# A conditioner's second weight stored block by block, and its small inputs packed in one DRAM tensor

## The chip, the cores and the metric

The kernel runs on the 8 cores of one Trainium2 chip. Each core takes 16 of the 128 sequences and runs the same program with its own copy of the weights; the cores exchange nothing. The metric is the device time of the slowest core, in microseconds (us).

## The reference, cut to what matters

Two layers are computed one after the other on `x` (128 sequences of 64 tokens, 256 features, float32) with one condition vector of 256 features per sequence.

```python
# layer 0: a token mixer of rank 8 whose factors are made from the condition
h = gelu(layernorm(cond, ln_g, ln_b) @ W1 + b1)        # W1: 256 x 256
w = h @ W2 + b2                                        # W2: 256 x 8192, float32, 8 MB
a1, bb1, a2, bb2 = split(w, 4)                         # each 256 x 8 per sequence
y = einsum('btr,bdr->btd', einsum('btd,bdr->btr', x, a1), bb1)
y = gelu(y)
x = einsum('btr,bdr->btd', einsum('btd,bdr->btr', y, a2), bb2) + x
# layer 1: a transformer block; norm1, norm2 are followed by a scale and shift from cond
h = film(rmsnorm(x, norm1_w), cond, film1_w, film1_b)
x = x + softmax(Q @ K.T / 16) @ V @ proj_w + proj_b    # Q, K, V from h
h = film(rmsnorm(x, norm2_w), cond, film2_w, film2_b)
x = x + gelu(h @ mlp_w1 + mlp_b1) @ mlp_w2 + mlp_b2
```

## The kernel before, in words

All loads are issued by SyncE (SP) on one DMA queue, in the order of the program, most of them without any wait: the program counts on them to land in about that order. Engines wait for a load by its semaphore.

The **conditioner** comes first. `cond` (16 x 256) is normalised on VectorE and ScalarE (L585 to L590). The vectors (biases, gains) arrive as 36 rows of 128 numbers in `vec_rows`; TensorE turns them (L818) and VectorE copies them out as columns, `vec_cols` (L593). Then TensorE turns the normalised condition (L821), VectorE scales it into `ln_t` (L597), TensorE multiplies by W1, `w1c_sb` (L838), and ScalarE makes the hidden vectors `hid` with Gelu (L426).

The **factors** come next. W2 is loaded in 16 blocks of 512 KB, one for each factor `m` (four of them), half of the hidden dimension `k` (two) and parity of the rank `odd` (two), at L350 into the tile `stream`. A block is 128 partitions of 4 KB. `factor(m, k, odd)` waits for its block and does four small products (L886). Between the factors stand the uses of them: `a_transpose` (L899), `to_rank` (L912, which needs `x`), `order_b` (L921), `from_rank` (L929) for the first mixer, then the same for the second. The second `order_b` stands right behind the last block, `factor(3, 1, 1)`.

The **rest** is layer 1: film products (L943), fused attention weights (L847), keys, values, scores, attention, and the MLP, whose products are done three times each on a high and a low part (L811 to L813). Its weights are loaded behind W2 on the same queue.

The order of everything is written by hand, engine by engine; nothing is scheduled. In the profile `cond_w` is the name of both `cond_w1` and `cond_w2` (numbers are left out), `cond_b` is `cond_b2`, and `b_sb` of the rows at L831 is the tile `b2_sb`.

Of the kernel before, what the change touches and what calls it, by code (L numbers as in the profile page):

```python
# [26 lines left out]
NCORES = 8  # L27
P = 128
D = 256
KT = D // P  # L30
R = 8
T = 64
B = 16
# [14 lines left out]
VECTORS = {"ln_g": KT, "ln_b": KT, "b1": KT, "q_b": KT, "k_b": KT, "v_b": KT, "proj_b": KT, "norm1_w": KT,  # L48
           "norm2_w": KT, "mlp_b2": KT, "film1_b": 2 * KT, "film2_b": 2 * KT, "mlp_b1": HT}
NV = sum(VECTORS.values())  # L50


def build_program(nc):
    def dram(name, shape, kind="ExternalInput"):
        return nc.dram_tensor(name, shape, F32, kind=kind).ap()

    cond_d = dram("cond", [B, D])
    condt_d = dram("cond_t", [P, KT, 2 * B])
    vec_d = dram("vectors", [NV, P])
    w1c_d = dram("cond_w1", [P, KT, D])  # L60
    b2_d = dram("cond_b2", [R, 4, D])
    w2c_d = dram("cond_w2", [4, KT, P, 2, R // 2, D])
    qk_d = dram("qk_t", [P, 2, KT, D])
    vp_d = dram("v_t_proj", [P, 2, KT, D])
    film_d = [dram(f"film{f}", [P, KT, 2 * D]) for f in range(2)]
# [6 lines left out]
    with ctx:  # L72
        def sb(name, shape, dt=F32):
            return ctx.enter_context(nc.sbuf_tensor(name, shape, dt))

        def sem(name):
            return ctx.enter_context(nc.semaphore(name))
# [4 lines left out]
        def w2c_sb(m):  # L82
            return stream[:, m, :].rearrange("p (k o g d) -> p k o g d", k=KT, o=2, g=R // 2)
# [23 lines left out]
        mean_var = sb("mean_var", [B, 2])  # L107
        cond_ln = sb("cond_ln", [B, 1])
        cond_rstd = sb("cond_rstd", [B, 1])
        cond_t = sb("cond_t_sb", [P, KT, 2 * B])  # L110
        ln_t = sb("ln_t", [P, KT, B])

        hid = sb("hid", [P, KT, 2, 2 * B])
        vec_rows = sb("vec_rows", [NV, P])
        vec_cols = sb("vec_cols", [P, NV])
        w1c_sb = sb("w1c_sb", [P, KT, D])
        b2_sb = sb("b2_sb", [R, 4, D])
        qk_sb = sb("qk_sb", [P, 2, KT, D])
        vp_in_sb = sb("vp_in_sb", [P, 2, KT, D])
# [4 lines left out]
        x_t = sb("x_sb", [P, NCH, KT, C])  # L124

        ident = sb("ident", [P, P])
# [65 lines left out]
        ps_q = [ctx.enter_context(nc.psum_tensor(f"ps_q{n}", [P, BANK], F32)) for n in range(UR)]  # L192
# [2 lines left out]
            return ps[:, n * C:(n + 1) * C]  # L195

        g_ps, vp_ps = ps_q[2], ps_q[3]
        vec_ps = ps_q[0][:, 0:NV]
        bias_rows_ps = ps_q[0][0:3 * P // 4, 0:D]
        bias_ps = ps_q[0][:, D:D + KT * 3 * P // 4].rearrange("p (k b) -> p k b", k=KT)  # L200
        const_ps = ps_q[0][:, NV:NV + 1]
        turned_ps = [ps[:, 0:D] for ps in (ps_c[NCH - 1], ps_c[0])]
# [12 lines left out]


        cond_in = sem("cond_in")
        condt_in = sem("condt_in")
        vec_in = sem("vec_in")
        w1c_in = sem("w1c_in")  # L220
        b2_in = sem("b2_in")
        qk_in = sem("qk_in")
        vp_in = sem("vp_in")
# [1 line left out]
        w2c_in = [[[sem(f"w2c_in{m}_{k}_{odd}") for odd in range(2)] for k in range(KT)] for m in range(4)]  # L225
# [7 lines left out]
        sel_made = sem("sel_made")  # L233
        order_made = sem("order_made")
        own_made = sem("own_made")
        vec_turned = sem("vec_turned")
        vec_done = sem("vec_done")
        derived = sem("derived")
        cond_step = sem("cond_step")
        cond_lnexp = sem("cond_lnexp")  # L240
# [103 lines left out]
        @block.sync  # L344
        def _(sp):
            sp.dma_start(cond_sb[:, :], cond_d).then_inc(cond_in, 16)
            for m in range(4):
                for k in range(KT):
                    for odd in range(2):
                        sp.dma_start(w2c_sb(m)[:, k, odd], w2c_d[m, k, :, odd]).then_inc(w2c_in[m][k][odd], 16)  # L350
                        if (m, k, odd) == (0, 0, 0):
                            sp.dma_start(vec_rows[:, :], vec_d).then_inc(vec_in, 16)
                            sp.dma_start(w1c_sb[:, :, :], w1c_d).then_inc(w1c_in, 16)
                        if (m, k, odd) == (0, 0, 1):
                            sp.dma_start(b2_sb[:, :, :], b2_d).then_inc(b2_in, 16)
                if m == 0:
                    sp.dma_start(x_t[:, :, :, :], x_d).then_inc(x_in, 16)
            sp.dma_start(cond_t[:, :, :], condt_d).then_inc(condt_in, 16)
            sp.dma_start(film_raw[0][:, :, :], film_d[0]).then_inc(film_in[0], 16)
            sp.dma_start(qk_sb[:, :, :, :], qk_d).then_inc(qk_in, 16)  # L360
            sp.dma_start(vp_in_sb[:, :, :, :], vp_d).then_inc(vp_in, 16)
            sp.wait_ge(factor_mm, 1)
            sp.dma_start(w1_raw, w1_d).then_inc(w1_in, 16)
            sp.dma_start(film_raw[1][:, :, :], film_d[1]).then_inc(film_in[1], 16)
            sp.dma_start(w2_raw, w2_d).then_inc(w2_in, 16)
            for p in range(NP):
                for d in range(KT):
                    sp.wait_ge(out_done, KT * p + d + 1)
                    sp.dma_start(out_d[p, d], out_sb[p][d]).then_inc(out_stored, 16)
            sp.wait_ge(out_stored, 16 * NP * KT)  # L370
# [212 lines left out]
        def _(dve):  # L583
# [5 lines left out]
            dve.wait_ge(cond_step, 2)  # L589
            dve.tensor_scalar(cond_n[:, :], cond_sb[:, :], mean_var[:, 0:1], cond_rstd[:, :], ALU.subtract,  # L590
                              ALU.mult).then_inc(cond_step, 1)
            dve.wait_ge(vec_turned, 1)
            dve.tensor_copy(vec_cols[:, :], vec_ps).then_inc(vec_done, 1)  # L593
            dve.wait_ge(vec_done, 1)
            dve.wait_ge(cond_turned, 1)
            for k in range(KT):
                dve.tensor_scalar(ln_t[:, k, :], cond_ps[:, k * B:(k + 1) * B], cols["ln_g"][:, k:k + 1],  # L597
# [210 lines left out]
        def _(pe):  # L808
# [5 lines left out]


            pe.wait_ge(ident_made, 1)
            pe.wait_ge(vec_in, 16)
            pe.transpose(vec_ps, vec_rows[:, :], ident[0:NV, 0:NV]).then_inc(vec_turned, 1)  # L818
            pe.wait_ge(cond_step, 3)
            for k in range(KT):  # L820
                last = pe.transpose(cond_ps[:, k * B:(k + 1) * B], cond_n[:, k * P:(k + 1) * P], ident[0:B, 0:B])  # L821
# [10 lines left out]


            pe.wait_ge(ln_done, KT)
            pe.wait_ge(w1c_in, 16)
            for j in range(KT):
                for k in range(KT):
                    last = pe.matmul(hidden_ps[:, j * B:(j + 1) * B], w1c_sb[:, k, j * P:(j + 1) * P], ln_t[:, k, :],  # L838
# [94 lines left out]
            def film_products(f):  # L933

                pe.wait_ge(film_in[f], 16)
                if f == 0:
                    pe.wait_ge(condt_in, 16)
                    pe.wait_ge(hid_done, 2 * KT)
                else:
                    pe.wait_ge(x1_done, NCH)  # L940
                for k in range(KT):
                    for j in range(2 * KT):
                        last = pe.matmul(film_rows_ps[f][2 * B * j:2 * B * (j + 1), :], cond_t[:, k, :],  # L943
                                         film_raw[f][:, k, j * P:(j + 1) * P], start=(k == 0), stop=(k == KT - 1))
                last.then_inc(film_mm[f], 1)
# [123 lines left out]
            factor(3, 1, 1)  # L1069
            order_b(1)  # L1070
            film_products(0)
            from_rank(1)
            film_transpose(0)
            score_weights()
            value_weights()
            mean_square(0, 0)
            bias_products()
            film_products(1)
            bias_transpose()
            mean_square(0, 1)  # L1080
# [93 lines left out]
```

## Time and profile before

| what | us |
|---|---|
| median of 3 runs | 131.54 (130.75 to 131.64) |
| the profiled execution | 131.92 |
| its span on the slowest core (cores 1 and 2) | 130.1 |
| its span on the fastest core (cores 3 and 4) | 124.9 |
| TensorE busy in the span (core 2) | 104.6 |
| ScalarE busy, VectorE busy | 58.0, 57.2 |

The profile has one execution of all eight cores; if no core is named, a row is of core 2, one of the two slowest. The span runs from a core's first to its last instruction. A granted clock of 1.00 is full speed of TensorE. The DMA share is the mean busy share of the core's 16 DMA engines, and GB/s is what they moved. The chain of waits goes back from the last instruction, at each step to what released it.

### The profile page before, as it was taken

The numbers are of one execution on the slowest core, as the hardware profiler recorded it, in microseconds if no ns is written. First come the engines' busy times: TensorE is split into PE (matmuls) and PEld (weight loads), VectorE is DVE, ScalarE is ACT, GpSimd is POOL, SyncE is SP. The second block draws the span as 40 slices with busy tenths as digits, with TensorE's granted clock in tenths as the row PEclk, the third lists the DMA queues.
The fourth block names the chain that finished last, engine by engine and source line by source line (L and its number), as shares of the span: only waits on it lengthen the run. The fifth ranks groups of instructions, "written<-read, shape, count | busy, mean of one in ns | idle before, by whom it ended". The sixth has DMA issues, their size and how long they took to land.

```text
span 130.1 us, 1860 instructions; the slowest of 8 cores (124.9 to 130.1 us)
## 1 busy us (share of the span) xinstructions
PE 104.6 (80%) x687; PEld 76.4 (59%) x687; DVE 57.2 (44%) x136; ACT 58.0 (45%) x124; POOL 11.9 (9%) x26
## 2 busy tenths in 40 slices
PE   0018978259439899799999948999999999999990
PEld 0018524015114486588779827888888888888870
DVE  1116002000001286997838599267674418533352
ACT  4402010013340246788675878499997222222300
POOL 6000000000000339000004200500000000000000
PEclk9999999986955999999999997799999999999999
DMA  1999999999999994000000000000000004000004
GB/s 16 118 285 309 373 271 326 173 337 302 258 347 330 335 349 174 10 3 5 3 0 0 0 5 0 0 0 0 0 0 5 0 0 161 0 0 3 0 0 161
DMA packets 4280, 15.15 MB, mean 116 GB/s; under 512 B 628, under 2 KB 680, under 8 KB 3888
## 3 DMA queue, kind: packets, MB, share of 16 engines
q1 hardware_dynamic: 4272, 15.04, 38.0%
q8 instruction: 5, 0.08, 0.2%
q14 instruction: 3, 0.02, 0.1%
HBM read 13.99 MB, written 1.05 MB: 116 GB/s over the span
## 4 chain that ended last, share of the span: by engine, by line
PE 62%; DMA 20%; SPq 8%; DVE 5%; issue 2%; ACT 1%
DMA stream<-cond_w 20%; SPq L350 6%; PE ps_q L813 6%; PE ps_q L812 6%; PE ps_q L811 6%; PE ps_q L979 6%; PE ps_c L963 6%; PE ps_c L813 5%; PE ps_c L812 5%; PE ps_c L811 5%; PE ps_c L1004 3%; PE ps_q L847 3%; PE ps_q L886 2%; PE ps_c L956 2%; PE ps_c L989 2%; DVE stream L666 2%
## 5 line engine op out<-in xcount | busy, mean ns | idle before, releaser
L512 ACT ACTIVATE x_sb<-ps_q,vec_cols 128x512 f32<-128x512 f32 x16 | 11.1, 694 | 17.0 <-PE ps_q L813 17.0
L886 PE MATMUL ps_q<-stream,hid 128*32 128x256 f32 x128 | 12.0, 500 | 7.3 <-DMA stream<-cond_w 7.3
L811 PE MATMUL ps_q<-h_hi,w_hi 128*128 128x512 f32 x32 | 13.1, 409 | 0.0
L813 PE MATMUL ps_q<-h_lo,w_hi 128*128 128x512 f32 x32 | 12.7, 398 | 0.0
L722 DVE TENSOR_TENSOR gelu_lo<-x_sb,gelu_hi 128x512 fp32r<-128x512 f32 x16 | 11.0, 690 | 3.9 <-ACT x_sb L512 3.1
L812 PE MATMUL ps_q<-h_hi,w_lo 128*128 128x512 f32 x32 | 12.7, 397 | 0.0
L812 PE MATMUL ps_c<-gelu_hi,w_lo 128*128 128x512 f32 x32 | 12.5, 389 | 0.0
L813 PE MATMUL ps_c<-gelu_lo,w_hi 128*128 128x512 f32 x32 | 12.5, 389 | 0.0
L811 PE MATMUL ps_c<-gelu_hi,w_hi 128*128 128x512 f32 x32 | 12.4, 389 | 0.0
L886 PEld LDWEIGHTS ps_q<-stream,hid 128*32 128x32 f32 x128 | 3.9, 133 | 13.3 <-DMA stream<-cond_w 9.7
L401 POOL TENSOR_TENSOR stream<-stream,film_sb 128x512 f32<-128x512 f32 x8 | 8.7, 1104 | 30.9 <-DVE stream L712 27.6
L625 DVE COPY a_sb<-ps_c 128x256 f32<-128x256 f32 x2 | 0.8, 425 | 22.3 <-PE ps_c L899 22.3
L963 PE MATMUL ps_c<-stream,g_sb 128*128 128x256 f32 x32 | 7.7, 385 | 0.9 <-DVE stream L669 0.9
L979 PE MATMUL ps_q<-vp_sb,stream 128*128 128x257 f32 x32 | 7.8, 386 | 0.0
L719 DVE CAST gelu_hi<-x_sb 128x512 fp32r<-128x512 f32 x8 | 3.4, 426 | 9.1 <-ACT x_sb L512 9.1
L818 PE MATMUL ps_q<-ident,vec_rows 36*128 36x36 f32 x1 | 0.3, 288 | 8.9 <-DMA vec_rows<-vectors 8.9
L811 PEld LDWEIGHTS ps_q<-h_hi,w_hi 128*128 128x128 f32 x32 | 6.3, 197 | 1.3
L963 PEld LDWEIGHTS ps_c<-stream,g_sb 128*128 128x128 f32 x32 | 5.8, 190 | 2.0 <-issue 1.2
L812 PEld LDWEIGHTS ps_q<-h_hi,w_lo 128*128 128x128 f32 x32 | 6.2, 194 | 1.3
L813 PEld LDWEIGHTS ps_q<-h_lo,w_hi 128*128 128x128 f32 x32 | 6.2, 192 | 1.3
L812 PEld LDWEIGHTS ps_c<-gelu_hi,w_lo 128*128 128x128 f32 x32 | 6.0, 188 | 1.3
L811 PEld LDWEIGHTS ps_c<-gelu_hi,w_hi 128*128 128x128 f32 x32 | 6.0, 188 | 1.3
(125 smaller groups left out, 176.4 us busy)
## 6 DMA issues: line engine op xcount, KB each, us to landing
stream<-cond_w SPq DMA_DIRECT2D x16, 512.0 KB, 18.4
stream<-mlp_w SPq DMA_DIRECT2D x2, 1024.0 KB, 21.2
x_sb<-x_t SPq DMA_DIRECT2D x1, 1024.0 KB, 12.5
film_raw<-film SPq DMA_DIRECT2D x2, 512.0 KB, 22.0
out_t<-gz SPq DMA_DIRECT2D x4, 256.0 KB, 2.0
qk_sb<-qk_t SPq DMA_DIRECT2D x1, 512.0 KB, 21.4
vp_in_sb<-v_t_proj SPq DMA_DIRECT2D x1, 512.0 KB, 21.0
w1c_sb<-cond_w SPq DMA_DIRECT2D x1, 256.0 KB, 7.4
```

The costliest lines, as they stand in the source:

```text
L350: sp.dma_start(w2c_sb(m)[:, k, odd], w2c_d[m, k, :, odd]).then_inc(w2c_in[m][k][odd], 16)
L401: pool.tensor_tensor(per_seq(to), per_seq(x1[c]), of_film(f, 0, c), ALU.mult).then_inc(gain_done[f], 1)
L512: act.activation(gelu_f[:, n % UR, :], u_slot[n % UR][:, :], ACT.Gelu, bias=cols["mlp_b1"][:, j:j + 1]).then_inc(gelu_done, 1)
L722: dve.tensor_tensor(gelu_lo[:, n % UR, :], gelu_f[:, n % UR, :], f32(gelu_hi[:, n % UR, :]), ALU.subtract).then_inc(gelu_lo_done, 1)
L811: pe.matmul(outp, w_hi, r_hi, start=start, stop=False)
L812: pe.matmul(outp, w_lo, r_hi, start=False, stop=False)
L813: return pe.matmul(outp, w_hi, r_lo, start=False, stop=stop)
L847: last = pe.matmul(half(ps, d), lhs[:, j, d * P:(d + 1) * P], rhs[:, j, :], start=(j == 0), stop=(j == KT - 1))
L886: last = pe.matmul(factor_ps[m][32 * g:32 * g + 32, :], hid[:, k, odd, :], w2c_sb(m)[:, k, odd, g, :], start=False, stop=ends)
L963: last = pe.matmul(half(ps_c[c], e), g_sb[:, k, e * P:(e + 1) * P], h1[c][:, k, :], start=(k == 0), stop=(k == KT - 1))
L979: last = pe.matmul(v_ps[c][j], h1[c][:, k, j * P:(j + 1) * P], vp_sb[:, k, :], start=(k == 0), stop=(k == KT - 1))
L1004: last = pe.matmul(ps_c[c][:, d * C + j * P:d * C + (j + 1) * P], v_sb[c][:, j, d * P:(d + 1) * P], pt_sb[c][:, j, :], start=True, stop=True)
```

## The change

W2 is stored with the parity `odd` ahead of the partition, so that the 512 KB of a block lie in one piece in DRAM: row p of a block follows row p-1 directly. Before, the rows of a block were 4 KB pieces, 8 KB apart, and the other parity's rows lay between them. What lands in SBUF is the same.

The separate small tensors `cond`, `cond_t`, `vectors`, `cond_w1` and `cond_b2` become one DRAM tensor `cond_head` of each core, read by three loads: `cond` (16 x 256), a head of 128 rows of 612 numbers (512 of W1, 36 of the vectors, now stored as columns, 64 of the transposed condition), and `b2`. The three loads stand ahead of all blocks of W2. `w1c_sb`, `vec_cols` and `cond_t` become views of the tile `head_sb`; the turn of the vectors (L818) and its copy (L593) fall away, and so do two semaphores between them.

```diff
-    cond_d = dram("cond", [B, D])
-    condt_d = dram("cond_t", [P, KT, 2 * B])
-    vec_d = dram("vectors", [NV, P])
-    w1c_d = dram("cond_w1", [P, KT, D])
-    b2_d = dram("cond_b2", [R, 4, D])
-    w2c_d = dram("cond_w2", [4, KT, P, 2, R // 2, D])
+    head_d = dram("cond_head", [P * HEAD + B * D + R * 4 * D])
+    rows_d = head_d[0:P * HEAD].rearrange("(p n) -> p n", p=P)
+    cond_d = head_d[P * HEAD:P * HEAD + B * D].rearrange("(b d) -> b d", b=B)
+    b2_d = head_d[P * HEAD + B * D:].rearrange("(r m d) -> r m d", r=R, m=4)
+    w2c_d = dram("cond_w2", [4, KT, 2, P, R // 2, D])
...
+        head_sb = sb("head_sb", [P, HEAD])
+        w1c_sb = head_sb[:, 0:KT * D].rearrange("p (k d) -> p k d", k=KT)
+        vec_cols = head_sb[:, KT * D:KT * D + NV]
+        cond_t = head_sb[:, KT * D + NV:].rearrange("p (k b) -> p k b", k=KT)
...
             sp.dma_start(cond_sb[:, :], cond_d).then_inc(cond_in, 16)
+            sp.dma_start(head_sb[:, :], rows_d).then_inc(head_in, 16)
+            sp.dma_start(b2_sb[:, :, :], b2_d).then_inc(b2_in, 16)
             for m in range(4):
                 for k in range(KT):
                     for odd in range(2):
-                        sp.dma_start(w2c_sb(m)[:, k, odd], w2c_d[m, k, :, odd]).then_inc(w2c_in[m][k][odd], 16)
-                        if (m, k, odd) == (0, 0, 0):
-                            sp.dma_start(vec_rows[:, :], vec_d).then_inc(vec_in, 16)
-                            sp.dma_start(w1c_sb[:, :, :], w1c_d).then_inc(w1c_in, 16)
-                        if (m, k, odd) == (0, 0, 1):
-                            sp.dma_start(b2_sb[:, :, :], b2_d).then_inc(b2_in, 16)
+                        sp.dma_start(w2c_sb(m)[:, k, odd], w2c_d[m, k, odd]).then_inc(w2c_in[m][k][odd], 16)
                 if m == 0:
                     sp.dma_start(x_t[:, :, :, :], x_d).then_inc(x_in, 16)
-            sp.dma_start(cond_t[:, :, :], condt_d).then_inc(condt_in, 16)
...
-            dve.wait_ge(vec_turned, 1)
-            dve.tensor_copy(vec_cols[:, :], vec_ps).then_inc(vec_done, 1)
-            dve.wait_ge(vec_done, 1)
+            dve.wait_ge(head_in, 16)
             dve.wait_ge(cond_turned, 1)
...
             pe.wait_ge(ident_made, 1)
-            pe.wait_ge(vec_in, 16)
-            pe.transpose(vec_ps, vec_rows[:, :], ident[0:NV, 0:NV]).then_inc(vec_turned, 1)
...
             pe.wait_ge(ln_done, KT)
-            pe.wait_ge(w1c_in, 16)
+            pe.wait_ge(head_in, 16)
...
                 if f == 0:
-                    pe.wait_ge(condt_in, 16)
                     pe.wait_ge(hid_done, 2 * KT)
...
-        "cond_w2": np.ascontiguousarray(np.asarray(L0_cond_W2).reshape(KT, P, 4, D, R // 2, 2).transpose(2, 0, 1, 5, 4, 3)),
+        "cond_w2": np.ascontiguousarray(np.asarray(L0_cond_W2).reshape(KT, P, 4, D, R // 2, 2).transpose(2, 0, 5, 1, 4, 3)),
```

On SP's queue, from the first load to the fused weights', the loads stood like this before (`film_raw` is a film weight, `qk_sb` and `vp_in_sb` the attention's weights):

```order
L346 DMA cond_sb<-cond 16x256
L350 DMA stream<-cond_w 128x1024
L352 DMA vec_rows<-vectors 36x128
L353 DMA w1c_sb<-cond_w 128x512
L350 DMA stream<-cond_w 128x1024
L355 DMA b_sb<-cond_b 8x1024
L350 DMA stream<-cond_w 128x1024 x2
L357 DMA x_sb<-x_t 128x2048
L350 DMA stream<-cond_w 128x1024 x12
L358 DMA cond_t_sb<-cond_t 128x64
L359 DMA film_raw<-film 128x1024
L360 DMA qk_sb<-qk_t 128x1024
```

And so they stand in the changed kernel:

```order
L341 DMA cond_sb<-cond_head 16x256
L342 DMA head_sb<-cond_head 128x612
L343 DMA b_sb<-cond_head 8x1024
L347 DMA stream<-cond_w 128x1024 x4
L349 DMA x_sb<-x_t 128x2048
L347 DMA stream<-cond_w 128x1024 x12
L350 DMA film_raw<-film 128x1024
L351 DMA qk_sb<-qk_t 128x1024
```

The 16 blocks keep their order and their place about `x`; the head and `b2` are now ahead of the first block, and nothing stands between the last block and the film weight.

On TensorE, from its start to the first use of a factor, stood before:

```order
L818 MATMUL ps_q<-ident,vec_rows 128x36
L821 MATMUL ps_q<-ident,cond_n 128x16 x2
L838 MATMUL ps_q<-ln_t,w1c_sb 128x16 x4
L831 MATMUL ps_q<-b_sb,sel 128x256 x2
L1046 MATMUL ps_q<-vec_cols,qb_rep 128x1 x2
L886 MATMUL ps_q<-stream,hid 32x256 x16
L899 MATMUL ps_c<-chunk_order,a_rows 128x128 x2
```

And now:

```order
L808 MATMUL ps_q<-ident,cond_n 128x16 x2
L825 MATMUL ps_q<-ln_t,head_sb 128x16 x4
L818 MATMUL ps_q<-b_sb,sel 128x256 x2
L1032 MATMUL ps_q<-head_sb,qb_rep 128x1 x2
L873 MATMUL ps_q<-stream,hid 32x256 x16
L886 MATMUL ps_c<-chunk_order,a_rows 128x128 x2
```

The turn of the vectors is gone from the front, and the product with W1 now waits for the head; all that follows stands as before.

## Rows read from the trace of the kernel before

**Rows 1.** The cores: span in us, mean granted clock of TensorE.

```profile
core 0: 125.4 us, clock 0.959
core 1: 130.1 us, clock 0.934
core 2: 130.1 us, clock 0.948
core 3: 124.9 us, clock 0.973
```

**Rows 2.** The page, part 4: the chain that ended last, shares by engine.

```profile
PE 62%; DMA 20%; SPq 8%; DVE 5%; issue 2%; ACT 1%
```

**Rows 3.** The chain in order of time, core 2: start us, us, what.

```profile
12.05 25.71 DMA stream<-cond_w
37.80 1.08 PE ps_q L886 x8
...
43.60 0.70 PE ps_c L921 x2
```

**Rows 4.** TensorE's timeline, core 2: start us, us, what, [idle before <-releaser].

```profile
8.88 0.29 PE L818 MATMUL ps_q<-ident,vec_rows 36*128 36x36 f32 x1 [8.88 <-DMA vec_rows<-vectors]
...
10.16 1.89 PE L838 MATMUL ps_q<-ln_t,w1c_sb 128*128 128x16 f32 x8 [0.66 <-DVE ln_t L597]
...
14.92 3.49 PE L886 MATMUL ps_q<-stream,hid 128*32 128x256 f32 x32
...
25.18 0.64 PE L886 MATMUL ps_q<-stream,hid 128*32 128x256 f32 x8 [2.17 <-DMA stream<-cond_w]
```

**Rows 5.** TensorE's waits, core 2: us in total, times, longest.

```profile
PE ps_q L886 <- DMA stream<-cond_w: 7.3, 4, 2.3
```

**Rows 6.** TensorE's timelines of cores 0, 1 and 3, in this order: the second order_b.

```profile
38.92 0.70 PE L921 MATMUL ps_c<-b_rows,chunk_order 128*128 128x256 f32 x2 [0.50 <-ACT b_rows L440]
43.50 0.70 PE L921 MATMUL ps_c<-b_rows,chunk_order 128*128 128x256 f32 x2 [0.51 <-ACT b_rows L440]
38.08 0.70 PE L921 MATMUL ps_c<-b_rows,chunk_order 128*128 128x256 f32 x2 [0.50 <-ACT b_rows L440]
```

**Rows 7.** Core 2 by stretch: engines' busy us, granted clock, DMA share, GB/s.

```profile
2.50:7.50 5.00, 0.00 (x0) 0.00 (x0) 0.84 (x3) 1.78 (x3) 0.42 (x3) 1.00 0.86 109
...
12.50:17.50 5.00, 5.00 (x35) 2.79 (x37) 0.16 (x1) 0.42 (x3) 0.00 (x0) 1.00 1.02 340
17.50:27.50 10.00, 5.81 (x66) 2.23 (x58) 0.85 (x2) 1.15 (x3) 0.00 (x0) 1.00 0.99 270
27.50:32.50 5.00, 4.23 (x41) 1.88 (x41) 0.00 (x0) 1.09 (x3) 0.00 (x0) 0.66 1.03 324
32.50:35.00 2.50, 0.92 (x10) 0.44 (x10) 0.00 (x0) 0.98 (x2) 0.00 (x0) 1.00 0.93 240
...
42.50:47.50 5.00, 4.50 (x54) 2.98 (x51) 1.95 (x8) 1.40 (x3) 1.07 (x4) 1.00 0.99 342
```

**Rows 8.** The same stretches of core 3.

```profile
2.50:7.50 5.00, 0.00 (x0) 0.00 (x0) 0.99 (x3) 1.78 (x3) 0.41 (x3) 1.00 0.84 211
...
12.50:17.50 5.00, 5.00 (x38) 2.31 (x37) 0.16 (x1) 0.00 (x0) 0.00 (x0) 1.00 1.03 370
17.50:27.50 10.00, 8.48 (x66) 3.21 (x62) 0.85 (x2) 0.93 (x3) 0.00 (x0) 1.00 0.98 286
27.50:32.50 5.00, 4.04 (x58) 1.75 (x50) 0.00 (x0) 3.56 (x7) 0.00 (x0) 1.00 1.04 377
32.50:35.00 2.50, 2.22 (x25) 0.99 (x22) 0.42 (x1) 0.39 (x1) 0.00 (x0) 0.67 0.97 340
...
42.50:47.50 5.00, 3.55 (x38) 2.26 (x36) 3.83 (x7) 2.97 (x6) 3.89 (x4) 1.00 0.75 261
```

**Rows 9.** Where x falls: SP's issue (chain), and its landing (page, part 6).

```profile
4.95 0.74 SPq L357
x_sb<-x_t SPq DMA_DIRECT2D x1, 1024.0 KB, 12.5
```

More of the change, by code:

```diff
@@ L50 @@
 NV = sum(VECTORS.values())
+HEAD = KT * D + NV + 2 * KT * B
 def build_program(nc):
@@ L109, in build_program @@
         cond_rstd = sb("cond_rstd", [B, 1])
-        cond_t = sb("cond_t_sb", [P, KT, 2 * B])
         ln_t = sb("ln_t", [P, KT, B])
         hid = sb("hid", [P, KT, 2, 2 * B])
-        vec_rows = sb("vec_rows", [NV, P])
-        vec_cols = sb("vec_cols", [P, NV])
-        w1c_sb = sb("w1c_sb", [P, KT, D])
+        head_sb = sb("head_sb", [P, HEAD])
+        w1c_sb = head_sb[:, 0:KT * D].rearrange("p (k d) -> p k d", k=KT)
+        vec_cols = head_sb[:, KT * D:KT * D + NV]
+        cond_t = head_sb[:, KT * D + NV:].rearrange("p (k b) -> p k b", k=KT)
         b2_sb = sb("b2_sb", [R, 4, D])
@@ L197, in build_program @@
         g_ps, vp_ps = ps_q[2], ps_q[3]
-        vec_ps = ps_q[0][:, 0:NV]
         bias_rows_ps = ps_q[0][0:3 * P // 4, 0:D]
@@ L217, in build_program @@
         cond_in = sem("cond_in")
-        condt_in = sem("condt_in")
-        vec_in = sem("vec_in")
-        w1c_in = sem("w1c_in")
+        head_in = sem("head_in")
         b2_in = sem("b2_in")
@@ L235, in build_program @@
         own_made = sem("own_made")
-        vec_turned = sem("vec_turned")
-        vec_done = sem("vec_done")
         derived = sem("derived")
@@ L1146 @@
     shared = {
-        "vectors": np.concatenate([np.asarray(vectors[n]).reshape(-1, P) for n in VECTORS]),
-        "cond_w1": by_partition(L0_cond_W1),
-        "cond_b2": np.ascontiguousarray(np.asarray(L0_cond_b2).reshape(4, D, R).transpose(2, 0, 1)),
-        "cond_w2": np.ascontiguousarray(np.asarray(L0_cond_W2).reshape(KT, P, 4, D, R // 2, 2).transpose(2, 0, 1, 5, 4, 3)),
+        "cond_w2": np.ascontiguousarray(np.asarray(L0_cond_W2).reshape(KT, P, 4, D, R // 2, 2).transpose(2, 0, 5, 1, 4, 3)),
         "qk_t": np.ascontiguousarray(np.stack([by_partition(np.asarray(w).T) for w in (L1_cond_q_w, L1_cond_k_w)], axis=1)),
@@ L1162, with head @@
     cond_t = np.concatenate([cond_t, cond_t], axis=3)
-    in_maps = [{**shared, "x_t": np.ascontiguousarray(x_t[n]), "cond": np.ascontiguousarray(cond[n]),
-                "cond_t": np.ascontiguousarray(cond_t[n])} for n in range(NCORES)]
+    vector_cols = np.concatenate([np.asarray(vectors[n]).reshape(-1, P) for n in VECTORS]).T
+    w1c = by_partition(L0_cond_W1).reshape(P, KT * D)
+    b2 = np.asarray(L0_cond_b2).reshape(4, D, R).transpose(2, 0, 1)
+    def head(n):
+        rows = np.concatenate([w1c, vector_cols, cond_t[n].reshape(P, -1)], axis=1)
+        return np.concatenate([rows.ravel(), cond[n].ravel(), b2.ravel()])
+    in_maps = [{**shared, "x_t": np.ascontiguousarray(x_t[n]), "cond_head": head(n)} for n in range(NCORES)]
     nc = bacc.Bacc("TRN2", target_bir_lowering=False, num_devices=1)
```

## Prediction, made before the changed kernel had run

> **What bounds the kernel now.** I read the cores first, since the time is the slowest core's. Cores 1 and 2 need 130.1 us, cores 0 and 3 some 5 us less, at clocks that differ by 2 to 4% [rows 1]. The chain of waits then says where core 2's time lies: 62% on TensorE, 20% on DMA [rows 2], and this DMA part is one piece, a block of W2 issued by 12.05 us that releases TensorE at 37.80 [rows 3]. Of what follows, the second `order_b` is the landmark: it stands right behind the last block. It starts at 43.60 on core 2 [rows 3], and at 38.92, 43.50 and 38.08 on cores 0, 1 and 3 [rows 6]. Taken from the spans [rows 1] this leaves 130.1 - 43.60 = 86.5, 125.4 - 38.92 = 86.5, 130.1 - 43.50 = 86.6 and 124.9 - 38.08 = 86.8 us. So the tail costs every core the same, and **the time is 86.6 us plus the moment at which the slowest core has all of W2**. That the two cores of this trace differ by 5 us is a difference of their loads alone.
>
> Up to there TensorE waits for the blocks: 7.3 us in four waits on core 2 [rows 5], the first at 25.18 for 2.17 us [rows 4]. The DMA engines are busy all the time (shares of 0.93 to 1.03 from 12.5 us on), yet their rate goes up and down, and on neighbouring cores together. I add cores 2 and 3, stretch by stretch [rows 7, 8]:
>
> 2.5 to 7.5 us: 109 + 211 = 320 GB/s. 12.5 to 17.5: 340 + 370 = 710. 17.5 to 27.5: 270 + 286 = 556. 27.5 to 32.5: 324 + 377 = 701. 32.5 to 35: 240 + 340 = 580. 42.5 to 47.5: 342 + 261 = 603, but with core 3's engines busy only 0.75 of the time; at a full share its 261 would be 348, and the sum 690.
>
> Some 700 GB/s is what the pair gets when all goes well. Below it lie the opening and two dips, 17.5 to 27.5 and 32.5 to 35. In both dips the two cores read W2, 4 KB pieces at a step of 8 KB. The stretch at 710 holds much of `x` on core 2 (issued at 4.95, landed 12.5 us later, at 17.5 [rows 9]), and the one at 690 film, attention and MLP weights: tensors that lie in DRAM in one piece.
>
> **The change, part by part.**
>
> *W2 in one piece per block.* Count, order and size of the blocks stay (16 of 512 KB, rows of 4 KB), so SP issues the same 16 loads for them. Only the addresses change. If the step of 8 KB is what makes the dips, they go: 10 us x (1 - 556/701) = 2.07 us, and 2.5 us x (1 - 580/701) = 0.43 us, together **-2.5 us**. One bound is no gain at all: the stretch 27.5 to 32.5 reads the same strided W2 on both cores at 701 GB/s, so the stride does not always hurt. The other is the dips and the opening's loss together, 5 us x (1 - 320/701) = 2.7 us, so -5.2 us. I take -2.5: the dips are nearest in kind to what the change touches, while the opening also holds a small tensor in one piece (W1) and starts with the first large packets, which speaks for a start-up that no layout mends.
>
> The Trainium skill speaks here against the change. Its page "DMA: Bandwidth & Descriptors", section "Latency and other measured facts", reports loss for a power-of-two row pitch from 512 KiB on, and lists tiles in one piece as a remedy. A pitch of 8 KB is far from that; by that rule the layout gains 0, and the time is that of the first rival below. No run shown here tells the two apart.
>
> *The small loads packed.* Ahead of the last block stand, before, `cond` 16, vectors 18, W1 256 and `b2` 32 KB; now also `cond_t`, 32 KB, which stood behind it. At core 2's 340 GB/s [rows 7] that is 32/340, **+0.1 us**. Four small loads become one: three completions fewer on the queue, which I set at nothing, as the engines work through the following block meanwhile (bounds 0 and -0.7 us, what SP's issue of one load takes [rows 9]).
>
> *The conditioner starts sooner.* Before, TensorE sits until 8.88 us for the vectors, which queue behind the first block [rows 4]; the product with W1 starts at 10.16 and the first factor at 14.92. By then core 2 had moved 5 us x 109 GB/s = 545 KB and a bit more. The head and `cond` are 322 KB, 3.0 us at that rate, so the head lands near 5.5 us (between 5.0, all at the faster core's rate, and 8.9, no gain). The chain from there to the first factor stays as it is less the turn of the vectors, so the factors could start some 3.4 us sooner. **I cost this at 0**: TensorE waits 2.17 us for a block at 25.18 anyway, and 7.3 us in all; it would wait longer. The cover is needed, though: if blocks land 2.5 us sooner, the 2.17 us of slack are gone, and the sooner start is what keeps TensorE from becoming the next to be late.
>
> *The turn of the vectors, its copy, two semaphores.* 0.29 us of TensorE and less of VectorE, both inside the same cover: 0.
>
> Sum: -2.5 + 0.1 = -2.4 us on the slow core. From the profiled execution's 131.92 that is 129.5. That execution lies 0.4 above the median of the runs shown, 131.54, which is the one to be compared with: **129.1 us**.
>
> **The rivals.**
>
> *The dips are not the stride's doing (no change).* They could come from the two cores of a pair asking one memory together, or from the addresses W2 has as a whole. For it: 701 GB/s in the middle of W2; both layouts move rows of 4 KB. The same bytes at the same rates give 131.54 + 0.1, less a little from the completions: 131.5 us, 130.4 to 132.6.
>
> The Trainium skill, page "HBM Reference", section "Specifications (TRN2)", gives 716 GB/s for the two cores of a memory domain. The good stretches (701 and 710) agree with that; it does not explain the dips, and it says that nothing beyond the mending of dips and opening is to be had from a layout.
>
> *A new dip (slower).* Before, two cores that are one block apart read the two parities, pieces at different places of their two copies. With blocks in one piece, and both cores starting with the same head, a pair may walk through the same addresses of its two copies in step, as it does at the start, where the sum is 320. For it: the opening, when both are at the same place, is the worst stretch; against it: in 42.5 to 47.5 the blocks in one piece run at 690. Its price is one more dip of the size of 17.5 to 27.5, +2.07 us: 133.6 us. It decides once the pair's sum over all of W2 falls under the 556 of that dip for over 10 us.
>
> *The opening goes too (much faster).* If the first block's 8 KB step makes the slow opening, the whole -5.2 us is won, and the slow core ends about where the fast ones do now: 131.54 - 5.2 + 0.1 = 126.4 us. Against it: the tail of 86.6 us stays, and core 3, with twice core 2's rate in the opening, shows that the pair shares badly whatever is read.
>
> **How the numbers follow.** The forecast has 0.45, no change 0.27, the new dip 0.15, the opening 0.13. The forecast's own range is 127.7 (half of the opening's loss won too) to 130.3 (half of the dips). A change of under 1%, 1.3 us, can hardly be told from none. Faster by more: 0.40 of the 0.45, the 0.13, and 0.02 of no change, 0.55. Slower by more: 0.13 of the new dip and 0.05 of no change, 0.18. Within 1%: the rest, 0.27. For 8 in 10 the range leaves out the outer part of the fastest case and the outer half of the slowest: 126.2 to 133.2.
>
> **What would show it.** Right: the pair's sum stays above 650 GB/s from 12.5 us until the last block, core 2's second `order_b` starts at 41.2 and not 43.6, and the tail behind it is still 86.6 us. The head lands near 5.5 us, the first factor starts before 12 us, and the waits of L886 (now L873) for blocks grow in sum although the time falls. Wrong: dips of 10 us under 560 that remain (no change); a sum under 560 for longer (slower); an opening above 500 GB/s (much faster). The forecast would also fail if the tail did not keep its length, through a lower clock behind longer waits.

## The result

The changed kernel takes 126.72 us (median of 4 runs, 125.68 to 128.06), the kernel before in the same measurement 131.31 (130.75 to 131.64): a ratio of 0.963, 95% interval 0.955 to 0.971, 4.6 us less. That is inside the range, but nearly twice the 2.4 us that were forecast.

The rows of the changed kernel below are those of a second measurement of it (126.59 us, called `e10` further down), since the execution profiled first was the slowest of the four (128.06 us). In some executions the cores of a die run at a lower granted clock and the time is some per cent longer: the ratios and times below leave these out, and I also give a **die time**, the longest core of a die whose four cores all kept a mean clock of 0.925 or more, as a median. For before it is 128.5 to 128.9 us; the whole time lies 2 to 2.5 us above it.

The cores of the changed kernel: span, and mean granted clock of TensorE.

```profile
core 0: 123.1 us, clock 0.929
core 1: 123.4 us, clock 0.928
core 2: 123.1 us, clock 0.986
core 3: 124.4 us, clock 0.973
core 4: 121.9 us, clock 1.000
core 5: 124.8 us, clock 0.972
core 6: 121.4 us, clock 0.984
core 7: 123.8 us, clock 0.944
```

The spread of some 5 us between the neighbours 0 and 1, 2 and 3 [rows 1] is down to 0.3 and 1.3 us; 4 and 5 still differ by 2.9. The landmark, the second `order_b`, now L908, is close together on all eight (35.78 to 37.94 us). TensorE's timelines of cores 0 to 3, in this order:

```profile
36.81 0.70 PE L908 MATMUL ps_c<-b_rows,chunk_order 128*128 128x256 f32 x2 [0.50 <-ACT b_rows L431]
37.94 0.70 PE L908 MATMUL ps_c<-b_rows,chunk_order 128*128 128x256 f32 x2 [0.50 <-ACT b_rows L431]
36.48 0.70 PE L908 MATMUL ps_c<-b_rows,chunk_order 128*128 128x256 f32 x2 [0.51 <-ACT b_rows L431]
36.61 0.70 PE L908 MATMUL ps_c<-b_rows,chunk_order 128*128 128x256 f32 x2 [0.50 <-ACT b_rows L431]
```

Against [rows 3, 6] cores 1 and 2 gained 5.6 and 7.1 us, cores 0 and 3 only 2.1 and 1.5. The loads by stretch, core 2 and then core 3, with the columns of [rows 7] (the last is GB/s):

```profile
2.50:7.50 5.00, 2.62 (x11) 2.50 (x12) 3.07 (x16) 2.05 (x5) 0.41 (x3) 1.00 0.86 213
7.50:12.50 5.00, 5.00 (x32) 2.55 (x31) 0.16 (x1) 0.50 (x4) 0.00 (x0) 1.00 1.04 341
12.50:17.50 5.00, 3.20 (x26) 1.17 (x26) 0.42 (x1) 0.38 (x1) 0.00 (x0) 1.00 0.98 320
17.50:27.50 10.00, 9.27 (x64) 3.55 (x60) 0.42 (x1) 0.77 (x2) 0.00 (x0) 1.00 0.99 333
27.50:32.50 5.00, 4.22 (x52) 1.43 (x50) 0.42 (x1) 3.73 (x6) 0.00 (x0) 1.00 1.02 360
32.50:35.00 2.50, 1.72 (x32) 0.64 (x24) 0.42 (x1) 0.00 (x0) 0.00 (x0) 1.00 1.00 306
```

```profile
2.50:7.50 5.00, 2.50 (x11) 2.39 (x12) 3.17 (x16) 1.94 (x4) 0.41 (x3) 1.00 0.85 215
...
17.50:27.50 10.00, 9.19 (x83) 3.22 (x75) 0.42 (x1) 1.44 (x4) 0.00 (x0) 1.00 1.01 325
...
32.50:35.00 2.50, 1.88 (x32) 0.68 (x24) 0.42 (x1) 0.00 (x0) 0.00 (x0) 1.00 1.04 331
```

The two dips of the pair are gone (556 to 658, 580 to 637 GB/s). The other pairs agree: in the long dip the four had 535 to 569 GB/s before and have 658 to 674 now. The opening is better too (320 to 428), and these two cores now have equal shares of it (cores 0 and 1 have 260 and 211). On core 2, up to 35 us, this is, each as rate difference times length: dips (333 - 270) x 10 + (306 - 240) x 2.5 = 795 KB, opening (213 - 109) x 5 + (341 - 315) x 5 = 650 KB, the other two stretches (320 - 340) x 5 + (360 - 324) x 5 = 80 KB. The 315 is before's rate in this row:

```profile
7.50:12.50 5.00, 2.96 (x12) 2.74 (x13) 2.38 (x14) 0.35 (x3) 0.00 (x0) 1.00 0.99 315
```

At the 338 GB/s that core 2 had behind the dips before (the row of 37.80 to 43.60, below), 2.35 + 1.9 + 0.25 = 4.5 of the 7.1 us. The other late cores of before, 1, 5 and 6, worked out the same way, gained 3.4 to 5.2 us of bytes, of 5.6 to 6.7 us at their landmarks.

The chain of waits of the changed kernel, from its slowest core, 5: shares, then pieces (start us, us, what).

```profile
PE 58%; DMA 29%; SPq 6%; ACT 2%; DVE 2%; issue 1%
```

```profile
7.63 15.26 DMA stream<-cond_w
...
25.29 20.51 DMA film_raw<-film
45.85 0.82 PE ps_c L929 x16
```

W2's last blocks are no longer in the chain: a film weight, behind W2 on the queue, now releases TensorE at 45.85. TensorE's timeline and its waits on core 5 show the price:

```profile
36.30 0.70 PE L908 MATMUL ps_c<-b_rows,chunk_order 128*128 128x256 f32 x2 [0.50 <-ACT b_rows L431]
...
45.85 0.82 PE L929 MATMUL ps_c<-film_raw,head_sb 128*32 128x128 f32 x16 [2.06 <-DMA film_raw<-film]
```

```profile
PE ps_c L929 <- DMA film_raw<-film: 2.1, 1, 2.1
...
PE ps_q L873 <- DMA stream<-cond_w: 1.3, 3, 0.7
```

### The profile page after: what moved, and what is told of

The parts are those of the page before. It is cut to its first block, busy times and chain, and to the rows that moved or that the text cites. A ratio compares the mean times of both kernels' runs of the same rounds, so it can differ in the third digit from the quotient of the medians.

```text
span 126.3 us, 1855 instructions; the slowest of 8 cores (121.7 to 126.3 us)
## 1 busy us (share of the span) xinstructions
PE 109.0 (86%) x686; PEld 77.6 (61%) x686; DVE 57.3 (45%) x135; ACT 57.9 (46%) x124; POOL 11.9 (9%) x26
## 3 DMA queue, kind: packets, MB, share of 16 engines
HBM read 13.99 MB, written 1.05 MB: 119 GB/s over the span
## 4 chain that ended last, share of the span: by engine, by line
PE 57%; DMA 30%; SPq 5%; DVE 4%; issue 1%; ACT 0%
DMA film_raw<-film 17%; DMA stream<-cond_w 13%; PE ps_c L949 7%; PE ps_q L801 6%; PE ps_q L800 6%; PE ps_q L802 6%; PE ps_q L965 6%; PE ps_c L802 6%; PE ps_c L801 6%; PE ps_c L800 6%; PE ps_c L990 3%; SPq L347 3%; PE ps_c L942 2%; PE ps_c L975 2%; DVE gz L720 1%
## 5 line engine op out<-in xcount | busy, mean ns | idle before, releaser
L503 ACT ACTIVATE x_sb<-ps_q,head_sb 128x512 f32<-128x512 f32 x16 | 11.1, 695 | 17.0 <-PE ps_q L802 17.0
L873 PE MATMUL ps_q<-stream,hid 128*32 128x256 f32 x128 | 13.9, 550 | 2.5 <-DMA stream<-cond_w 2.4
L801 PE MATMUL ps_c<-gelu_hi,w_lo 128*128 128x512 f32 x32 | 12.5, 389 | 0.0
L802 PE MATMUL ps_c<-gelu_lo,w_hi 128*128 128x512 f32 x32 | 12.5, 389 | 0.0
L949 PE MATMUL ps_c<-stream,g_sb 128*128 128x256 f32 x32 | 9.1, 436 | 0.0
L949 PEld LDWEIGHTS ps_c<-stream,g_sb 128*128 128x128 f32 x32 | 6.7, 215 | 1.1
L802 PEld LDWEIGHTS ps_c<-gelu_lo,w_hi 128*128 128x128 f32 x32 | 6.0, 188 | 1.2
```

The lines of the kernel that those rows point to most:

```text
L503: act.activation(gelu_f[:, n % UR, :], u_slot[n % UR][:, :], ACT.Gelu, bias=cols["mlp_b1"][:, j:j + 1]).then_inc(gelu_done, 1)
L801: pe.matmul(outp, w_lo, r_hi, start=False, stop=False)
L802: return pe.matmul(outp, w_hi, r_lo, start=False, stop=stop)
L873: last = pe.matmul(factor_ps[m][32 * g:32 * g + 32, :], hid[:, k, odd, :], w2c_sb(m)[:, k, odd, g, :], start=False, stop=ends)
L949: last = pe.matmul(half(ps_c[c], e), g_sb[:, k, e * P:(e + 1) * P], h1[c][:, k, :], start=(k == 0), stop=(k == KT - 1))
```

## The experiments

All start from the kernel before unless said. The first table has what the loads did: GB/s of cores 2 and 3 together in each kernel's profiled execution, worked out as in [rows 7, 8], and the die time ("none" where no die kept its clock). "Changed" is `e10`.

| kernel | W2's rows of 4 KB in DRAM | 2.5-7.5 | 7.5-12.5 | 12.5-17.5 | 17.5-27.5 | 27.5-32.5 | 32.5-35 | die time |
|---|---|---|---|---|---|---|---|---|
| before | step 8 KB | 320 | 646 | 710 | 556 | 701 | 580 | 128.7 |
| changed | one piece | 428 | 665 | 652 | 658 | 723 | 637 | 124.4 |
| e1 | one piece | 455 | 649 | 659 | 670 | 693 | 648 | 123.7 |
| e2 | step 8 KB, with the head | 347 | 659 | 676 | 581 | 745 | 567 | 129.8 |
| e3 | step 16 KB | 334 | 697 | 684 | 571 | 669 | 605 | 128.65 |
| e4 | step 8.5 KB | 497 | 545 | 641 | 668 | 621 | 646 | 126.4 |
| e5 | one piece, then step 8 KB | 472 | 646 | 583 | 673 | 572 | 643 | 126.45 |
| e6 | step 8 KB, then one piece | 459 | 606 | 645 | 676 | 688 | 619 | 125.6 |
| e7 | step 8 KB, both parities read at once | 518 | 623 | 646 | 668 | 704 | 637 | 124.8 |
| e9 | one piece, neighbours 64 KB apart | 470 | 475 | 537 | 509 | 536 | 546 | none |
| e12 | 16 KB read, 16 KB left out | 436 | 640 | 663 | 669 | 698 | 569 | 124.8 |
| e13 | step 64 KB | 523 | 560 | 609 | 650 | 626 | 634 | 125.85 |

**The two halves of the change.** `e1` has only the layout, `e2` only the head, packed and early:

```diff
-    w2c_d = dram("cond_w2", [4, KT, P, 2, R // 2, D])
+    w2c_d = dram("cond_w2", [4, KT, 2, P, R // 2, D])
...
-                        sp.dma_start(w2c_sb(m)[:, k, odd], w2c_d[m, k, :, odd]).then_inc(w2c_in[m][k][odd], 16)
+                        sp.dma_start(w2c_sb(m)[:, k, odd], w2c_d[m, k, odd]).then_inc(w2c_in[m][k][odd], 16)
```

`e2` is the changed kernel with these lines the other way round.

> The kernel before with W2 alone stored block by block; the small loads, their order and the turn of the vectors stay as they were. Layout theory: the dips and most of the slow opening go, all cores have W2 by 36 to 37 us, and the time is 126 to 128 us; TensorE, which starts on the factors only at about 14.9 us, may be late by up to 1 us where it was covered before. Head theory (the order of the first loads makes the opening, and the opening makes the lag of one core of each pair): time 130 to 132 us, dips at 17.5 to 27.5 us stay.

> The changed kernel with W2 stored as before (rows of a block 8 KB apart); head, order of loads and columns as in the change. Layout theory: 130.5 to 132 us, the pair's sum falls under 600 GB/s in 17.5 to 27.5 us again and one core of each pair has its last block some 4 us after the other; TensorE starts the factors before 11 us and waits the longer for blocks. Head theory: 126 to 128 us.

`e1`: ratio 0.967 (0.955 to 0.978), 125.5 to 126.5 us. `e2`: 131.6 and 131.7, no gain. Core 2 by stretch, `e1` and then `e2`:

```profile
2.50:7.50 5.00, 0.61 (x3) 0.47 (x3) 2.83 (x14) 1.78 (x3) 0.41 (x3) 1.00 0.96 218
17.50:27.50 10.00, 6.96 (x84) 2.78 (x84) 0.55 (x2) 2.07 (x5) 0.00 (x0) 1.00 1.00 335
```

```profile
2.50:7.50 5.00, 2.66 (x11) 2.55 (x12) 3.02 (x16) 2.09 (x5) 0.42 (x3) 1.00 0.90 196
17.50:27.50 10.00, 7.87 (x50) 2.00 (x40) 0.42 (x1) 0.38 (x1) 0.00 (x0) 1.00 0.96 302
```

The layout alone is the whole gain, and it mends the opening as well: 455 GB/s for the pair in `e1`, 347 in `e2`, although `e2` starts with a tensor in one piece.

`e10` is the changed kernel and `e11` is `e1`, once more beside each other, to price the head on top of the layout:

> The changed kernel once more, beside the one with blocks alone on the same chip. If the packed head and the sooner conditioner are worth nothing (cover: TensorE waits for blocks): the two within 0.5 us of each other, 126 to 127 us. If they are the next bound after the loads, as the prediction held for gains above 2.2 us: this one 0.5 to 2 us faster.

> The kernel before with W2 alone stored block by block, once more. Worth of the head nothing: within 0.5 us of the changed kernel, 125.8 to 127 us. Head needed as cover: 127 to 128.5 us.

Die times 124.4 and 123.4, single times 126.59 and 128.2 against 127.07. The sooner conditioner and the packing are worth nothing that this shows, within some 1 us.

**Which part of W2.** `e5` has only the first factor's four blocks in one piece, `e6` all but these:

```diff
+    w2a_d = dram("cond_w2a", [KT, 2, P, R // 2, D])
+    w2b_d = dram("cond_w2b", [3, KT, P, 2, R // 2, D])
...
+                        sp.dma_start(w2c_sb(m)[:, k, odd], w2a_d[k, odd] if m == 0 else w2b_d[m - 1, k, :, odd]).then_inc(w2c_in[m][k][odd], 16)
```

> The kernel before with the first factor's four blocks in one piece each, in a tensor of their own, and the other twelve with rows 8 KB apart as before. If the opening is a start-up that no layout mends (the prediction's step): opening as before, 320 GB/s for a pair, time 130 to 132 us. If the layout makes the opening: about 450 GB/s for a pair in 2.5 to 7.5 us, the two cores of a pair level at x, and the dips at 17.5 to 27.5 us stay; of the gain of 4.5 us some 1.5 to 2.5 us, time 128.5 to 130 us. If the dips are only an echo of the lag that the opening leaves: the dips go too, 126 to 127.5 us.

> The counterpart: the first factor's four blocks with rows 8 KB apart, the other twelve in one piece each. If layout acts block by block: the slow opening stays (320 GB/s), no dips after x, time 127.5 to 129 us, and with the run of the first factor the two gains add up to about 4.5 us. If the opening makes the dips: dips stay, 130 to 132 us.

`e5`: 129.2 us (one run); `e6`: 126.81 and 128.29. Each has a part of the gain. In `e5` the dips did not stay: they moved to other stretches (583 and 572, and much the same on the other pairs). In `e6`, whose first blocks are strided as before, no dip is left after 12.5 us; its opening is 459 on this pair but 358 on cores 6 and 7, shared 118 and 240, nearly as before. So a dip belongs to no fixed stretch of time, and the opening follows the first blocks only in part. That what was loaded before decides is a guess: `e5`'s blocks also lie in another tensor, at other addresses.

**The step, or the holes.** `e3` steps 16 KB, `e4` 8.5 KB (128 numbers of padding behind each pair of rows), `e13` 64 KB; `e12` reads four rows in one piece and leaves four out; `e7` keeps before's tensor and reads both parities of a block pair in one load of 1 MB, in order of address:

```diff
+    w2c_d = dram("cond_w2", [4, P, KT, 2, R // 2, D])             # e3, read as w2c_d[m, :, k, odd]
+    w2c_d = dram("cond_w2", [4, KT, P, R * D + W2_PAD])           # e4, W2_PAD = 128
+    w2c_d = dram("cond_w2", [P, 4, KT, 2, R // 2, D])             # e13, read as w2c_d[:, m, k, odd]
+    w2c_d = dram("cond_w2", [4, KT, P // 4, 2, 4, R * D // 2])    # e12, read as w2c_d[m, k, :, odd]
+                    sp.dma_start(w2c_sb(m)[:, k], w2c_d[m, k]).then_inc(w2c_in[m][k][0], 16)    # e7
```

> The kernel before with the four blocks of one factor interleaved row by row in W2, so that the rows of a block are 16 KB apart and not 8 KB. If the rate falls with the pitch because every load then touches a smaller part of the memory at a time: slower than before, 134 to 145 us, with deeper dips. If it only matters that rows do not follow one another: the same as before, 130 to 132.5 us. If the pitch is nothing and the dips come from elsewhere: the same too, with the dips at the same places.

> The kernel before with 512 bytes of padding behind each 8 KB row of W2: the rows of a block are 8.5 KB apart, still not in one piece. If the loss comes from the power of two in the step (many rows falling on the same part of the memory): the dips go, 126 to 128 us. If it comes from rows not lying in one piece: the same as before, 130 to 132.5 us.

> The kernel before with its W2 unchanged in DRAM (parities row by row), but both parities of a half loaded by one load of 1 MB, rows of 8 KB that follow one another: eight loads and not sixteen, and a product waits for twice as much. If reading every other 4 KB is what lowers the rate: no dips, the pair above 640 GB/s, W2 in by 36 to 37 us, 126 to 128.5 us (the coarser waits may cost up to 1.5 us). If the data's place in DRAM is what matters and not the order of reading: dips as before, 131 to 133 us.

> The kernel before with the two parities interleaved in W2 by groups of four rows and not by single rows: a load reads 16 KB, skips 16 KB, and so on. If the rate depends on rows that lie next to each other in DRAM along a load, as the run with rows dealt out says: most of the gain is there, 126 to 128.5 us, no dips. If any hole in the stretch that a load reads makes the dips: 130 to 132 us, dips as before.

> The kernel before with all 16 blocks interleaved row by row in W2: rows of a block 64 KB apart, as neighbouring rows are in the run with rows dealt out, but without other rows of the same load between them. If the step of 64 KB makes that run slow: as slow, 136 to 143 us, the pair at 480 to 550 GB/s throughout. If the cause there is that many DMA engines read next to each other at once: like the steps of 8 and 16 KB, 130 to 132 us with the two dips.

`e3`: ratio 1.002 (0.995 to 1.009), dips in the same stretches as before. `e4` has only its die time, which keeps about half of the gain; its slow stretch behind the opening is now 7.5 to 12.5 us (545). `e7`: ratio 0.968 (0.955 to 0.981), so where the data lies in DRAM is not the cause, only what is read one after the other, or in one load: its loads are 1 MB, with rows of 8 KB. `e12` too has only its die time, 124.8, against 123.7 and 123.4 of `e1` and `e11`: holes as such cost 1 us or nothing. `e13`: 127.61 (one run) and die time 125.85, faster than both expectations; 7.5 to 12.5 us is slow here too (560). Its step is the largest, so the loss does not grow with the step.

**Is a block in one piece enough?** `e9` stores each block in one 512 KB piece, but deals the rows so that neighbours in the order of reading lie 64 KB apart:

```diff
+    w2c_d = dram("cond_w2", [4, KT, 2, 8, 16, R * D // 2])
...
+                        sp.dma_start(w2c_sb(m)[:, k, odd].rearrange("p g d -> p (g d)"), w2c_d[m, k, odd].rearrange("b a n -> a b n")).then_inc(w2c_in[m][k][odd], 16)
```

> The kernel before with W2 stored block by block, but the 128 rows of a block dealt out inside it: row p = 8 a + b lies at place 16 b + a, so that a load reads all of one 512 KB piece, while rows that follow one another in SBUF lie 64 KB apart in DRAM. If the loss comes from rows that do not follow one another (as the run with 16 KB between rows, which was no slower than 8 KB, could mean): dips and slow opening return, 130 to 132 us. If what counts is that one load covers its stretch of DRAM without holes: no dips, the pair above 600 GB/s after 7.5 us, 125.5 to 127.5 us, as with the blocks alone.

137.86 us in the fastest of five runs, slower than both expectations. Core 2 and core 3 in the stretch of the long dip:

```profile
17.50:27.50 10.00, 6.17 (x52) 1.79 (x52) 0.85 (x2) 0.15 (x1) 0.00 (x0) 0.67 1.03 269
```

```profile
17.50:27.50 10.00, 5.41 (x42) 1.60 (x42) 0.85 (x2) 0.00 (x0) 0.00 (x0) 0.64 1.03 240
```

The engines are as busy as ever (1.03), at 509 GB/s for the pair. So one piece alone is not enough: with neighbours in the order of reading 64 KB apart inside it, the pair loses more than with any step. The step of 64 KB alone does not explain it either: `e13` has it too, and 650.

**The film weight.** `e8` is the changed kernel with the second film weight's load further forward on SP's queue, ahead of the first MLP weight and of SP's wait for the first factor:

```diff
+            sp.dma_start(film_raw[1][:, :, :], film_d[1]).then_inc(film_in[1], 16)
...
-            sp.dma_start(film_raw[1][:, :, :], film_d[1]).then_inc(film_in[1], 16)
```

> The changed kernel with the second film weight loaded ahead of the first MLP weight, where it stood behind it. The wait for this weight at L929 (1.85 us on the slowest core of the changed kernel's profile) goes, as the load moves ahead by 1 MB, some 2.7 us; the split of the MLP weight starts no later, since ScalarE reaches it only at 49 us. Time 0.5 to 1.5 us below the changed kernel's: 125 to 126.2 us. If other work takes the place of the wait at once: 126 to 127 us.

Ratio 0.971 (0.958 to 0.984), 126.71 and 127.17: no gain over the changed kernel, a miss. The wait of L929 is gone, yet on core 5 the tail stays at 124.8 - 36.69 = 88.1 us.

**TensorE's clock behind the long waits.** Before, behind its last wait of 2.30 us, core 2's TensorE ran for 5.8 us at a mean granted clock of 0.64, between its two levels (1.2 and 2.4 GHz). The stretch, and the timeline:

```profile
37.80:43.60 5.80, 5.30 (x50) 1.93 (x50) 0.85 (x2) 0.38 (x1) 0.41 (x2) 0.64 1.03 338
```

```profile
37.80 1.08 PE L886 MATMUL ps_q<-stream,hid 128*32 128x256 f32 x8 [2.30 <-DMA stream<-cond_w]
...
40.29 1.90 PE L912 MATMUL ps_c<-gz,a_sb 128*32 128x256 f32 x16
```

The changed kernel, with waits of at most 1.12 us there, takes 0.64 and 1.05 us for the same groups. `e14` and `e15` leave the loads alone and fill the waits with products that nobody reads:

```diff
+FILL = {11: 3, 12: 5}      # e15; e14: {7: 12, 8: 6, 11: 8, 12: 12}
...
+                for _ in range(FILL.get(4 * m + 2 * k + odd, 0)):
+                    pe.matmul(ps_q[1][0:32, 256:512], hid[:, 0, 0, :], w1c_sb[:, 0, :], start=True, stop=True)
                 pe.wait_ge(w2c_in[m][k][odd], 16)
```

> The loads of before, and TensorE kept busy in the four long waits for blocks of W2 (products of hid with W1 into an unused part of a PSUM bank, 38 of them, some 0.16 us each at full clock, read by nobody). Theory: behind the last long wait of before, core 2's TensorE had a granted clock of 0.64 for 5.8 us, which costs 2.0 us (products of 1.08, 0.69, 1.08 and 1.90 us that take 0.64, 0.44, 0.64 and 1.05 in the changed kernel); with the waits filled, the clock there is above 0.9, the second order_b of the slow cores starts near 41.6 instead of 43.6 us, and the whole time falls by 1.5 to 2 us, without any change of the loads. Rival: the last blocks' landing sets the landmark whatever the clock; then TensorE waits for them instead, the landmark stays within 0.5 us of 43.6, and the time within 0.5 us of before or above it by what the filler holds up (at most 1 us).

> As e14, with less filler: there one filling product took 0.43 us (24 records in 5.1 us), not 0.16, and the 38 of them were some 16 us of work, far longer than the waits. Now 3 products (1.3 us) ahead of the wait that was 1.58 us on core 2 and 5 (2.1 us) ahead of the one that was 2.30; the loads are those of before. Theory of the clock: on the cores whose waits were long, the granted clock behind the second of them is above 0.9 and the second order_b starts near 41.6 instead of 43.6 us, at most 42.2; the whole time falls by 1 to 2 us. Rival: the clock stays up but the last three blocks then make TensorE wait, and the landmark stays above 43 us; time within 0.5 us of before. On cores that had waited 1.2 us or less, the filler adds some 2 us (landmark near 40.3), which sets no end.

`e14` was 140.24 us and told nothing of the clock, since a filling product took 0.43 us and not 0.16. `e15` is the sound one: ratio 1.001 (0.996 to 1.007). Core 2's stretch and TensorE's timeline in it:

```profile
37.80:43.60 5.80, 4.13 (x66) 1.96 (x62) 0.72 (x2) 0.77 (x2) 1.07 (x4) 1.00 1.01 362
```

```profile
39.31 0.64 PE L890 MATMUL ps_q<-stream,hid 128*32 128x256 f32 x8 [0.54 <-DMA stream<-cond_w]
40.57 0.64 PE L890 MATMUL ps_q<-stream,hid 128*32 128x256 f32 x8 [0.62 <-DMA stream<-cond_w]
41.72 0.70 PE L925 MATMUL ps_c<-b_rows,chunk_order 128*128 128x256 f32 x2 [0.50 <-ACT b_rows L442]
```

The clock stays at 1.00 and the landmark comes at 41.72, as the theory had it; but the last blocks now make TensorE wait, as the rival had it, and the whole time does not move. The run also shows how late these blocks are: core 2 from the span's start to its last block, in `e15` and in the changed kernel, and before to the start of its last two blocks' products.

```profile
0.00:40.57 40.57, 27.71 (x213) 13.40 (x213) 5.22 (x22) 8.71 (x17) 2.15 (x14) 1.00 0.91 272
```

```profile
0.00:35.34 35.34, 26.02 (x197) 11.85 (x197) 5.03 (x21) 8.71 (x17) 2.15 (x14) 1.00 0.92 294
```

```profile
0.00:41.99 41.99, 23.60 (x189) 11.72 (x193) 4.80 (x21) 8.72 (x17) 2.15 (x14) 0.88 0.93 265
```

40.57 x 272 = 11.0 MB had moved when the last block was whole, against 35.34 x 294 = 10.4 MB. The loads up to the last block are 9.8 MB in both, so with a step of 8 KB later loads overtake the last blocks by some 0.6 MB more, 1.8 us at 338 GB/s. All cores on which TensorE waited for the last block say the same: 10.6 to 11.7 MB, median 11.0, in before, `e2`, `e3` and `e15` (15 cores); 10.2 to 11.2, median 10.4, in the changed kernel's two profiles, `e1`, `e8` and `e11` (34 cores).

Before moved 41.99 x 265 = 11.1 MB by 41.99, so it reaches 11.0 MB at about 41.7 us, 1.1 us later than `e15`. By this estimate 1.1 of the 1.9 us by which the landmark came sooner in `e15` are its sooner loads in that execution, and at most some 0.8 us the clock. With the unmoved ratio: the lower clock lay mostly beside loads that were late anyway.

## Why the prediction was right in direction and wrong in size

- **The dips go, by the layout.** Right: the pair stays above 630 GB/s from 12.5 us on (the sign asked for 650), `e1` and `e2` put it on the layout alone, and on core 2 the dips are worth 2.35 us (the term was 2.5), on core 3 1.1.
- **"The opening also holds a small tensor in one piece, which speaks for a start-up that no layout mends."** Wrong, and the first of the mis-sized terms: taken as 0, it measured 1.9 us on core 2. `e1`, `e2` and `e5` (455, 347, 472 GB/s) show the layout mending most of it. The rival "the opening goes too" gave 126.4 us and named this mechanism; its own sign, over 500 GB/s, was not reached (428). It had 0.13, too little.
- **The price from the pair's sums.** The second: the end is set by the slower core of a pair, and the strided reads were also shared unevenly. Up to 35 us core 2 gained 4.5 us of bytes, core 3, by the same working, only about 0.3. The mean of the two, 2.4, meets the forecast by chance, which had no opening in it; the time follows the slow one. That a pair "shares badly whatever is read" fell too: 109 and 211 GB/s in the opening became 213 and 215.
- **"It stands right behind the last block."** Wrong as read: the block that releases TensorE at 37.80 [rows 3] is the 13th of 16. By `e15` the last three are overtaken by later loads, an estimated 1.8 us more, which the sum put at nothing. Together 4.5 + 1.8 = 6.3 of core 2's 7.1 us; what holds the other 0.8 is open, the clock perhaps, which `e15` does not exclude for so small a part.
- **The tail of 86.6 us.** It holds for cores 0 and 2 of the changed kernel (86.3, 86.6), but not for the slowest: core 5 has 124.8 - 36.30 = 88.5. The claim that it costs every core the same was read from four cores of before; of the others, core 7 had 88.2 and core 4 85.0. Why tails differ by 3 us is open; `e8` shows that the film wait alone is not it. Little of the time hangs on it: core 2's 7.1 us do not count in full because other cores are the late ones now. The latest landmark went from 43.60 to 37.94 (core 1), 5.7 us, and the longest span from 130.1 to 124.8, 5.3 us. (The clocks of [rows 1] differ by 1 to 4%, not by 2 to 4.)
- **The sooner start.** The head landed 3.1 us after its issue at 1.19, at 4.3 us (forecast near 5.5), and core 2's first factor starts at 10.01 instead of 14.92 [rows 4]; both as foreseen or better (rows below: the chain and the page's DMA issues, of core 5, and TensorE's timeline of core 2). But "the cover is needed" was wrong: `e1` and `e11`, with the late start, are as fast. And the waits for blocks did not grow: core 2's 7.3 us [rows 5] became 2.0, and no core has more than 4.0.

```profile
1.19 0.41 SPq L342
```

```profile
head_sb<-cond_head SPq DMA_DIRECT2D x1, 306.0 KB, 3.1
```

```profile
10.01 3.95 PE L873 MATMUL ps_q<-stream,hid 128*32 128x256 f32 x32
```

- **No change and a new dip.** Both fall by the ratio and the table. `e9` shows that the slower rival's kind of loss exists, in another order of reading.

The rule of the Trainium skill that was weighed ("DMA: Bandwidth & Descriptors", "Latency and other measured facts") has loss for large power-of-two row pitches, from 512 KiB on, and by it the layout would have gained nothing. The measurement decides: on both cores of a pair, rows of 4 KB lose at steps of 8 and 16 KB, 4.3 us of die time. Its remedy of tiles in one piece held here; `e9` adds the order within the piece.

## What to carry to other kernels

Where both cores of a pair stream weights and a load's rate dips while its engines stay busy, lay the tensor out in the order in which it is read, or read whole runs of addresses in one load. Price it from the slower core of the pair, its opening included, and not from the pair's mean. Before a stage is credited with the slowest core's gain, look at where the other cores come in: here core 2 won 7.1 us at the landmark, and the longest span 5.3, as other cores became the late ones.

## What the runs showed of the hardware

- Rows of 4 KB read at steps of 8 and 16 KB cost a pair 15% of its rate in one stretch and nothing in the next (556 and 701 GB/s), on both cores at the same time and on all four pairs. A step of 8.5 or 64 KB lost less, with its own slow stretch from 7.5 to 12.5 us (545 and 560), 16 KB pieces with 16 KB holes little or nothing, rows dealt within one piece most (509). No single property (step, power of two, holes) puts these in order. What about the addresses sets the rate stays open.
- Reads at steps of 8 and 16 KB could be shared very unevenly by the cores of a pair (109 and 211 GB/s in the opening before, 218 and 116 in `e3`); steps of 8.5 and 64 KB evenly (245 and 252, 263 and 260). Reads in one piece ran from 213 and 215 (the changed kernel) to 272 and 200 (`e5`).
- Where TensorE waited for the last block, it was whole after 10.6 to 11.7 MB of a core's traffic at steps of 8 and 16 KB (median 11.0), after 10.2 to 11.2 MB in one piece (median 10.4). Which part of the loads lags stays open.
- On core 2, TensorE's granted clock was 0.64 behind waits of 1.58 and 2.30 us, and 1.00 where products filled them (`e15`). The length of the wait alone does not set it: core 1 of the changed kernel had 0.50 from 32.20 to 36.50 us, behind waits for blocks of at most 0.80 us. Filling the waits gained no time (ratio 1.001).
